# Matrix scatters issued later than the attention gathers, a first propagation step that takes row blocks as they fill, and chunks of equal width

### What does this kernel compute?

```python
x = layernorm(x + attention(x, src, dst, ...))
def body(_, h):
    return 0.9 * segment_sum(edge_weight[:, None] * h[src], dst) + 0.1 * x
x = layernorm(x + fori_loop(0, 10, body, x))
# layers 2 (attention) and 3 (tensor product) follow
```

### Which lines change?

In the attention loop the four scatters of a group no longer follow its own targets at once. They are issued in halves of two, so that 70 of the 104 groups are out when the loop ends; the next 10 groups are issued in the layer end, and the last 24 in `propagate`. Targets and weights of all groups are kept in SBUF. `propagate` starts its first step before A is complete: SyncE loads row block k once a semaphore says that `need[k]` groups have landed (group g counts as landed when group g + 4 is about to be issued). The fold of the extra rows moves from the layer end to the end of the first step, where the extra rows also add their part to the first product by themselves (`h_cross`). After the write back the six kept blocks and the last one are loaded a second time. The chunks become seven of 448 columns (the last one 437). Three of the seven groups of flips move from the end of a step into the first row block of the next one.

```diff
+BESIDE_GATHERS, BESIDE_FINISH = 70, 10
...
+def scatter_half(pool, d, c, g, half):
+    b = g % RING
+    if half == 0:
+        if g >= RING:
+            pool.wait_ge(c.scattered[b], g // RING * (G * 16))
+            pool.sem_inc(c.landed, 1)
+    for t in (2 * half, 2 * half + 1):
+        pool.indirect_dma_start(d.A.rearrange("(n o) -> n o", o=1),
+                                bass.IndirectOffsetOnAxis(ap=c.to[:, g * G + t:g * G + t + 1], axis=0),
+                                c.add[:, g * G + t:g * G + t + 1], None).then_inc(c.scattered[b], 16)
...
 def stream_softmax(nc, d, c, name, H, window, table, V0, scatter):
...
             for g in range(-AHEAD, NG):
-                b = g % RING
-                if scatter and g >= 0:
-                    pool.wait_ge(targets, g + 1)
-                    pool.wait_ge(sums, g + 1)
-                    pool.sem_inc(passed, 1)
-                    for t in range(G):
-                        pool.indirect_dma_start(
-                            d.A.rearrange("(n o) -> n o", o=1),
-                            bass.IndirectOffsetOnAxis(ap=to[b][:, t:t + 1], axis=0),
-                            add[b][:, t:t + 1], None).then_inc(scattered[b], 16)
...
+                while scatter and g >= 0 and issued * NG < (g + 1) * 2 * BESIDE_GATHERS:
+                    part, half = issued // 2, issued % 2
+                    if half == 0:
+                        pool.wait_ge(targets, part + 1)
+                        pool.wait_ge(sums, part + 1)
+                    scatter_half(pool, d, c, part, half)
+                    issued += 1
...
 # finish_layer: the fold of the extra rows is gone; GpSimd has instead
+            for g in scatters:
+                for half in range(2):
+                    scatter_half(pool, d, c, g, half)
...
-def propagate(nc, d, c):
+def propagate(nc, d, c, scatters):
...
-    CH = 512
+    BANK, CH = 512, 448
...
         @block.sync
+            for k in range(TN):
+                sp.wait_ge(c.landed, sp.value_load(c.need[0:1, k:k + 1], min_val=1, max_val=NG))
+                if k < KEEP:
+                    load_kept(k)
+                elif k < TAIL:
+                    load_ring(0, k)
+                else:
+                    load_tail()
+            sp.wait_ge(c.landed, NG)
+            sp.wait_ge(used[0], turns + 1)
+            sp.dma_start(extra, d.A[NC * NC:TRASH].rearrange("(p r) -> p r", p=NG)).then_inc(extra_in, 16)
+            sp.wait_ge(x_stored, 16)
+            sp.wait_ge(scattered, 32)
+            sp.wait_ge(block_done, len(chunks))
+            for k in range(KEEP):
+                load_kept(k)
+            load_tail()
+            with sp.Fori(1, STEPS) as i:
                 for k in range(KEEP, TAIL):
+                    load_ring(i, k)
+        @block.gpsimd
+            for g in scatters:
+                for half in range(2):
+                    scatter_half(pool, d, c, g, half)
...
+            pool.wait_ge(used[1], turns + 1)
+            for k in range(2):
+                pool.indirect_dma_start(whole[:, halves[k]], None, half_rows,
+                                        bass.IndirectOffsetOnAxis(ap=c.halves[:, k:k + 1],
+                                                                  axis=0)).then_inc(gathered, 16)
+            pool.wait_ge(added, len(pieces))
+            for k in range(2):
+                pool.indirect_dma_start(half_rows, bass.IndirectOffsetOnAxis(ap=c.halves[:, k:k + 1], axis=0),
+                                        whole[:, halves[k]], None).then_inc(scattered, 16)
...
         @block.tensor
+            for k in range(TAIL):
+                row_block(0, k, False)
+            tail_block(0)
+            pe.wait_ge(extra_in, 16)
+            pe.wait_ge(h_crossed, 16)
+            for n, ((a, z), (b, e)) in enumerate(zip(chunks, pieces)):
+                if n:
+                    pe.wait_ge(added, n)
+                nc.tensor.matmul(p_fold[0:NG, 0:e - b], c.same_row[:], extra[:, b:e], start=True,
+                                 stop=True).then_inc(folded, 1)
+                nc.tensor.matmul(p_chunk[n], h_cross[:], extra[:, a:z], start=False, stop=True).then_inc(block_done, 1)
+            pe.wait_ge(added, len(pieces))
+            for q in range(SOON):
+                flip_back(0, q)
+            with pe.Fori(1, STEPS) as i:
                 for k in order:
...
+        # row_block, in block k == 0 of a step: flips of the last three quads
+                    if k == 0 and n in (1, 3, 5):
+                        flip_back(i, SOON + n // 2)
```

More of the change, by code:

```diff
@@ L545, in stream_softmax @@
             to_f = s.sb("to_f", [P, G])
-            to = [s.sb(f"to{b}", [P, G], I32) for b in ring]
-            add = [s.sb(f"add{b}", [P, G]) for b in ring]
+            before = s.sb("before", [1, TN, NG])
+            need_f = s.sb("need_f", [1, TN])
             keyed = [s.sem(f"keyed{b}") for b in ring]
-            scattered = [s.sem(f"scattered{b}") for b in ring]
-            same_ready, chosen, added, targets, sums = (s.sem(n) for n in (
-                "same_ready", "chosen", "added", "targets", "sums"))
+            same_ready, chosen, added, targets, sums, needed = (s.sem(n) for n in (
+                "same_ready", "chosen", "added", "targets", "sums", "needed"))
         ready = [s.sem(f"ready{b}") for b in ring]
@@ L1011, in _, with finish_layer @@
             last.then_inc(joined, 1)
-def finish_layer(nc, d, c, name, copies=2, divide=None, inner=None, out=None, crossed=False):
+def finish_layer(nc, d, c, name, copies=2, divide=None, inner=None, out=None, scatters=()):
     with Stage(nc, name) as s:
@@ L1032, in finish_layer @@
         p_den = [s.ps(f"p_den{k}", [P, 4, R]) for k in range(BANKS)]
[L1033 to L1041, removed]
         loaded, chained, flipped, taken, meaned, squared, asked, rooted, shifted, ended, stored = (
@@ L1184, in _ @@
             dve.wait_ge(ended, TN)
-def propagate(nc, d, c):
+def propagate(nc, d, c, scatters):
     SLOTS, KEEP = 3, 6
-    TAIL, HALF = TN - 1, P // 2
+    TAIL, HALF, EXTRA = TN - 1, P // 2, TN
     order = list(range(12)) + [TAIL] + list(range(12, TAIL))
-    CH = 512
+    BANK, CH = 512, 448
     chunks = [(k, min(k + CH, N)) for k in range(0, N, CH)]
-    assert (TAIL - KEEP) % SLOTS == 0 and N - TAIL * P <= HALF
-    pairs, spare = len(chunks) // 2, TAIL * P
+    wide = [(k, min(k + BANK, N)) for k in range(0, N, BANK)]
+    pieces = [(k * CH, NC if k == len(chunks) - 1 else k * CH + CH) for k in range(len(chunks))]
+    assert (TAIL - KEEP) % SLOTS == 0 and N - TAIL * P <= HALF and len(chunks) == len(wide)
+    assert NC - pieces[-1][0] <= BANK
+    pairs = len(chunks) // 2
+    spare = 2 * pairs * CH
     with Stage(nc, "prop") as s:
         kept = [s.sb(f"kept{k}", [P, NC])[:] for k in range(KEEP - 2)] + [c.acc[:, 3, 0:NC], c.den[:, 0:NC]]
-        tail = s.sb("tail", [P, pairs * CH + P])
+        tail = s.sb("tail", [P, (pairs + 1) * CH])
         ring = [s.sb(f"ring{k}", [P, NC]) for k in range(SLOTS)]
+        h_cross = s.sb("h_cross", [NG, D])
+        extra, whole = ring[0][0:NG, :], ring[1][0:NG, :]
         h = c.acc[:, 2, 0:NC].rearrange("p (t f) -> p t f", f=D)
         ht, x01 = c.acc[:, 0, 0:NC], c.acc[:, 1, 0:NC]
-        p_h = s.ps("p_h", [P, len(chunks) * CH])
+        p_h = s.ps("p_h", [P, len(chunks) * BANK])
+        p_chunk = [p_h[:, n * BANK:n * BANK + z - a] for n, (a, z) in enumerate(chunks)]
         p_t = s.ps("p_t", [P, 4, P])
-        x_flipped, x01_ready, h_ready, evacuated, block_done, flipped, tail_in, doubled = (
-            s.sem(n) for n in ("x_flipped", "x01_ready", "h_ready", "evacuated", "block_done", "flipped", "tail_in",
-                               "doubled"))
+        p_fold = p_t[:].rearrange("p t e -> p (t e)")
+        x_flipped, x01_ready, h_ready, evacuated, block_done, flipped, tail_in = (
+            s.sem(n) for n in ("x_flipped", "x01_ready", "h_ready", "evacuated", "block_done", "flipped", "tail_in"))
+        x_stored, h_crossed, extra_in, gathered, folded, added, scattered = (
+            s.sem(n) for n in ("x_stored", "h_crossed", "extra_in", "gathered", "folded", "added", "scattered"))
         kept_in = [s.sem(f"kept_in{k}") for k in range(KEEP)]
@@ L1216, in propagate @@
         quads = [(k, min(k + 4, TN)) for k in range(0, TN, 4)]
+        SOON = len(quads) - 3
+        back = list(range(SOON, len(quads))) + list(range(SOON))
         A = d.A[0:NC * NC].rearrange("(k p r) -> k p r", k=TN, p=P)
+        half_rows = d.A[0:TRASH].rearrange("(n r) -> n r", r=NC // 2)
+        halves = [slice(k * (NC // 2), (k + 1) * (NC // 2)) for k in range(2)]
         @block.sync
         def _(sp):
-            sp.dma_start(h[HALF:P, TAIL, :], c.x[0:HALF, TAIL, :]).then_inc(doubled, 16)
@@ L1222, in _, with load_kept, load_tail @@
-            for k in range(KEEP):
+            def load_kept(k):
                 sp.dma_start(kept[k], A[k]).then_inc(kept_in[k], 16)
```

(147 more changed lines are left out.)

99 lines of the change are left out of this document (38 added, 61 removed).

### What did one profiled run look like?

How to read it: one execution, slowest core, us unless ns; L and a number is a source line. 1 busy time by engine, 2 the same in 40 slices (tenths; PEclk the granted TensorE clock), 3 DMA queues, 4 the chain that set the end, 5 groups by cost and what they waited for, 6 DMA issues and landing times. The chain is left out here.

```text
span 4089.5 us, 65693 instructions
## 1 busy us (share of the span) xinstructions
PE 3129.0 (77%) x17443; PEld 2130.3 (52%) x17443; DVE 2001.4 (49%) x6186; ACT 1127.0 (28%) x3703; POOL 1703.2 (42%) x1686
## 2 busy tenths in 40 slices
PE   3166666666666999999999999973777774798997
PEld 1155555555555444444444444442555554688886
DVE  3187787777786000000000000023999995777776
ACT  1133333333332000000000000012888872333332
POOL 1177777777773000000000000003777771677774
PEclk9566666666666999999999999986777886899999
DMA  8833333333332856645664575543333330555553
GB/s 313 288 105 103 102 100 100 100 103 103 101 94 66 308 184 222 251 174 185 255 217 176 185 287 184 185 160 86 77 76 77 77 71 13 164 138 137 138 138 95
DMA packets 274928, 606.92 MB, mean 148 GB/s; under 512 B 111496, under 2 KB 192062, under 8 KB 247262
## 3 DMA queue, kind: packets, MB, share of 16 engines
q1 hardware_dynamic: 193838, 433.09, 31.2%
q0 software_dynamic: 80448, 166.56, 15.4%
q10 hardware_dynamic: 576, 6.55, 0.4%
HBM read 546.93 MB, written 59.06 MB: 148 GB/s over the span
## 5 line engine op out<-in xcount | busy, mean ns | idle before, releaser
L1281 PE MATMUL prop_p_h<-prop_ring,all_acc 128*128 128x512 f32 (+1 forms) x2520 | 977.5, 547 | 0.0
L1281 PEld LDWEIGHTS prop_p_h<-prop_ring,all_acc 128*128 128x128 f32 x2520 | 449.2, 190 | 497.9 <-issue 497.3
L1308 DVE SCALAR_TENSOR_TENSOR all_acc<-prop_p_h,all_acc 128x512 f32<-128x512 f32 (+1 forms) x70 | 43.5, 622 | 1353.4 <-PE prop_p_h L1281 1353.4
L248 POOL MEMSET all_acc<- 128x13312 f32 (+1 forms) x3 | 28.0, 9342 | 1530.2 <-POOLq L65 1530.2
L1453 PE MATMUL tp_p_sum<-tp_pick,tp_msg 128*128 128x128 f32 x4160 | 490.8, 278 | 71.2 <-DVE tp_msg L1408 71.2
L1453 PEld LDWEIGHTS tp_p_sum<-tp_pick,tp_msg 128*128 128x128 f32 x4160 | 473.2, 192 | 89.2 <-issue 76.7
L625 POOL DMA_INDIRECT attn_gat<-scratch_kv_rows,all_index x416 | 419.5, 1008 | 232.0 <-issue 231.7
L1357 POOL DMA_INDIRECT tp_gat<-scratch_tp_rows,all_index x416 | 419.8, 1009 | 165.3 <-issue 104.2
L625 POOL DMA_INDIRECT gat_gat<-scratch_xw_rows,all_index x416 | 407.1, 978 | 188.3 <-issue 127.7
L615 POOL DMA_INDIRECT scratch_A<-attn_add,attn_to x416 | 408.9, 983 | 146.6 <-issue 146.6
L1319 ACT COPY all_acc<-prop_p_t 128x512 f32<-128x512 f32 (+1 forms) x70 | 37.8, 539 | 1366.8 <-PE prop_p_t L1246 1366.8
(11 more groups left out here) (245 smaller groups left out, 4976.7 us busy)
## 6 DMA issues: line engine op xcount, KB each, us to landing
prop_ring<-scratch_A SPq DMA_DIRECT2D x180, 1600.0 KB
scratch_A<-start_zeros SPq DMA_DIRECT2D x21, 1600.0 KB
attn_win<-scratch_q_rows SPq DMA_DIRECT2D x416, 64.0 KB
attn_key_row<-scratch_key SPq DMA_DIRECT2D x104, 256.0 KB
attn_gat<-scratch_kv_rows,all_index POOLq DMA_INDIRECT x416
scratch_A<-attn_add,attn_to POOLq DMA_INDIRECT x416
gat_gat<-scratch_xw_rows,all_index POOLq DMA_INDIRECT x416
gat_win<-scratch_dst_rows SPq DMA_DIRECT2D x416, 16.0 KB
```

Source lines behind the costliest of these rows:

```text
L1281: last = nc.tensor.matmul(p_h[:, a:z], h[:, k, :], rows[:, a:z], start=k == 0, stop=k == TAIL - 1)
L1308: nc.vector.scalar_tensor_tensor(ht[:, a:z], p_h[:, a:z], 1.0 - ALPHA, x01[:, a:z], ALU.mult, ALU.add).then_inc(evacuated, 1)
```

### How long did it take before?

| What | Value |
|---|---|
| Time, median of 3 runs | 4092.84 us (4088.27 to 4094.71) |
| The profiled execution's own time / its span | 4091.24 us / 4089.5 us |
| Mean granted TensorE clock | 0.835 |
| Busy: PE, DVE, POOL, ACT | 77%, 49%, 42%, 28% |

### What happened to the run time?

The kernel now needs 3.7% less time.

The changed kernel takes 3941.68 us (median of 4 runs, 3940.14 to 3943.76), the kernel before 4093.78 us in the same comparison. The ratio is 0.963, with a 95% interval of 0.9615 to 0.9648: 152 us faster, inside the forecast range but 34 us above the forecast of 3908. The profiled execution has a span of 3940.1 us (before: 4089.5).

What follows compares the result with a forecast made beforehand. The prediction took the attention loop to be bound by GpSimd's issue of indirect transfers. Its terms, -150 + 3 + 25 - 45 - 18 = -185 us, lead from 4093 to 3908 us, range 3865 to 3965.

Steps and rivals of the forecast that it cites:

- The loop's gain: Attention loop: fewer scatters cut the group period from 10.4 to 8.95 us, both engines nearly full; minus 150 us.
- The layer end: End of the layer: it loses its fold but must hold 40 scatters; plus 3 us.
- The first step: First propagation step: scatters run beside matmuls, serial work follows; about 25 us more from flips of x to second step.
- nearly in time: First propagation step: 125 us of scatters beside about 135 us of matmuls, so row blocks should hardly be late.
- new serial chain: Behind the first step: extra rows loaded, seven folds and adds (about 11 us), write back, first reload of a kept block.
- The strongest rival: First step: scatters beside 300 GB/s loads slow two- or threefold, loop gain halves; about 4110 us, chance of slower 0.04.
- Chunks and flips: Ten propagation steps: equal chunks save 0.19 us a block, minus 45 us; moved flips hide waiting, minus 18 us.

### Why the forecast held, and what was mis-sized in it

The forecast was 185 us faster, 3908 us; the kernel became 152 us faster, 3941.7 us. Between the two profiled executions the forecast missed by 36 us: 21 in the first propagation step, 9 in the unchanged rest of the program, 7 in the attention loop and 3 in the layer end, less 4.5 in the other nine steps.

**The main cause is that the attention loop lost its limit, GpSimd's issue of indirect transfers.** Each takes 1.28 to 1.30 us, and a group went from eight to 6.7 of them on average; the loop's period fell from 10.4 to 8.94 us, and DVE's 158.5 us of waits for gathers (200 to 1100 us) went to none. With all scatters back in the loop and everything else of the change kept, DVE waited 145.8 us for gathers again and the kernel took 4053.9 us, as against 3941.7 and, before the change, 4093.8. So the moved scatters carry 112 of the 152 us: 136 us in the loop, less what they cost behind it. The rest of the change nets about 40 (35 when that run is set against the kernel before of its own comparison).

**The loop's gain, forecast -150 us, measured -143: the period was right almost to the digit (8.95 us forecast, 8.94 measured), but the forecast named the wrong engine, so the digit is partly luck.** It had GpSimd at 8.7 us a group just above DVE, with both nearly full. With no scatter in the loop at all the period stayed at 8.94 us (905 DVE instructions in 300 us, 906 with 70 groups in it), and GpSimd waited for DVE. DVE, 93% busy, is the limit after the change: moving more scatters out buys nothing there. The gain came out 7 us smaller because the loop before was not at 10.4 us a group throughout: from 200 to 500 us it ran at 10.1 (800 DVE instructions).

**The layer end, forecast +3 us, measured +6.** Its 40 scatters end it: GpSimd issues them from 1131 to 1182 us, DVE is done at 1175 us, and the flips of x start at 1186. Without scatters in it the layer end took 45.2 us, with them 55.6, before (with the fold of the extra rows) 49.6. The forecast had priced the scatters rightly, at 52 us, and left out the 4 us between the last of them and the flips.

**The first step is where the forecast failed.** It said that the row blocks would be loaded nearly in time, and that a new serial chain behind the first product (extra rows loaded, seven folds and adds in about 11 us, write back, reload) would make the time from the flips of x to the second step about 25 us longer, 18.7 net of equal chunks and moved flips. It became 39.6 us longer, a miss of 21 us, the largest. By place: 5.3 us before the first row block, 1.0 in the product, 33.3 behind it, where 37.4 us stand instead of 4.1. By cause, each from a run:

- The fold behind the first step cost 26.5 us: without it, its write back and the second load, the stretch fell from 187.5 to 161.0 us. The forecast gave the seven pieces 11 us; they took 16.9. The first two, behind a wait of 5 us for the extra rows, ran at a granted clock of 0.50 and took 7.7 us with 1.3 us of waiting for DVE; the other five took 9.1, which for seven would be 12.8. Windows of the changed kernel over those stages:

```profile
1336.10:1341.00 4.90, 0.01 (x1) 0.00 (x0) 0.00 (x0) 0.00 (x0) 0.00 (x0) 0.85 0.75 161
1341.00:1348.80 7.80, 6.40 (x8) 2.44 (x9) 1.78 (x3) 0.00 (x0) 0.00 (x0) 0.50 0.10 30
1348.80:1358.00 9.20, 9.15 (x22) 3.39 (x21) 6.37 (x11) 0.00 (x0) 0.00 (x0) 0.95 0.00 0
1358.00:1363.50 5.50, 2.47 (x16) 1.60 (x16) 0.66 (x2) 2.34 (x4) 2.01 (x2) 0.99 0.60 170
1363.50:1373.50 10.00, 0.01 (x1) 0.04 (x1) 0.00 (x0) 0.00 (x0) 0.00 (x0) 0.50 0.72 271
```

  Five serial pieces can be read here: a load (4.9 us), fold at the low clock (7.8), fold at nearly full clock (9.2), flips beside the start of the write back (5.5), and PE idle for the rest of it and the reload (10.0). The second step then begins at a clock of 0.50, but so it did without the fold (0.51), so this start is no cost of the chain.

- A 1.6 MB store of x stood ahead of the first block load in the same queue; the forecast had overlooked it. Put behind the loads, the wait for the first block fell from 8.64 to 2.91 us and the stretch by 3.9 us.
- Scatters beside the loads: with all of them in the loop the stretch took 179.7 us, so they cost 7.8 us. "Nearly in time" was right; the waits for blocks 22 and 23 are 4.3 us of it.

These three are single differences from the changed kernel and not strictly additive.

The forecast also took 5.8 us a block, the pace of the first four blocks of the first step before, for the pace of loads. The trace has another reason: PE did not wait within these blocks, and its granted clock was 0.58 in their first 3 us, 0.85 in the next 3 and 1.00 from there on.

**The strongest rival, that 4-byte scatters beside the loads would slow down two- or threefold, did not happen.** In the changed kernel they keep their spacing of 1.27 us while the loads move 287 to 309 GB/s. Here 32 of them leave in 40 us (POOL) beside 309 GB/s:

```profile
1240.00:1280.00 40.00, 40.00 (x108) 20.29 (x107) 0.00 (x0) 0.00 (x0) 30.33 (x32) 1.00 0.91 309
```

The Trainium skill, DMA: Bandwidth & Descriptors, section "SWDGE vs HWDGE vs iDMA", says that a DMA engine takes turns between the queues that software and hardware generated descriptors come from. The trace agrees as far as it goes: neither side starved. It was issue on GpSimd, 480 us for 376 scatters, that starved the first step when 94 groups were left to it: the kernel then took 4293.5 us.

**Chunks and flips, forecast -45 and -18 us over ten steps, hence -56.7 in the last nine; measured -61.2, by two misses that cancel, which is luck.** With 512-column chunks put back alone the nine steps took 1226.4 us: the chunks gave 26.7 us (40.5 forecast), 0.12 us a block and not 0.19. A full-rate block became 0.13 us shorter (5.38 to 5.25 us) and the small last block 0.25 us longer; why the 53-column pair had cost only that much, no run shows. The moved flips gave 34.5 us (16.2 forecast), 3.8 us a step. The forecast counted only the idle time between the flips. It missed that behind these flips the clock was at its lower level: the first matmuls of the next step ran at 0.52, and the first four blocks took 23.2 us as against about 21.5 at full clock, 1.7 us a step. The second step starts at the lower level in either kernel, so over the other eight this is an estimated 14 us; what remains, some 21 us, is idle time and what goes with it. The Trainium skill, TensorE: Matmul & The Clock Gate, section "HAM oscillation — how this bites in real kernels", describes a kernel whose bursts of matmuls start at half rate again after each wait of 3 to 5 us for a DMA. The trace agrees that a burst behind a waiting stretch can start so, and here with shorter waits, of 0.6 to 0.8 us between flips: 0.52 behind them, 1.00 when the same flips stand between matmuls of a block. Whether the waits or the flips themselves let the clock fall is open, as the change shortened the waits and put matmuls around the flips at once.

**What the forecast had no term for:** the rest of the program, whose code is unchanged, was 9.0 us longer in the profiled execution. No run shows why.

### What carries over to other kernels?

When one engine's instruction issue bounds a loop, price the move by the period of the next engine and stop moving work once that is reached: here 70 of 104 groups in the loop were few enough, and with none in it the loop was no faster (no number between 70 and 104 was run). Work that is moved off a loop lands somewhere: look at the serial chain it leaves behind the stage that now waits for it (load, fold, write back, reload), and price each link with the clock that PE has after a wait. A step boundary with short waits costs more than its idle time, since the matmuls behind it may run at the lower clock.

### What did the runs show of the hardware?

- Where GpSimd waited for nothing else, indirect transfers left it every 1.27 to 1.30 us on average, gathers of keys and values and 4-byte scatters alike: with DVE busy for 80% or 93% of the time, with DVE idle, and beside transfers of 100 or of 300 GB/s.
- The flips that end a step, with waits of 0.6 to 0.8 us between them (PE busy for 1.85 of 4 us), were followed by a granted clock of 0.50 to 0.58 over the next 3 us at all nine boundaries between steps of the kernel before. With three of the seven groups of flips between the matmuls of a block it was 1.00 at the boundaries behind steps two to nine.
- From the first matmul behind propagation to the end, in identical code, the profiled executions took 1357.0 (no fold), 1357.6 (512-column chunks), 1358.0 (before), 1360.4 (all scatters in the loop), 1364.8 (none in the loop), 1367.0 (changed kernel) and 1368.1 us (store moved). No edit explains the order, and no run was made for it; it stays open. It puts some 10 us of doubt on every difference of totals above, and it is why the parts are compared stretch by stretch.
